# One run of value and row-sum products per attention tile, k transposes and gate ahead of it

### What is the reference?

```python
x = x + attn(layernorm(x), w_qkv, w_proj)         # 16 heads of 32, RoPE on q and k, softmax
x = x + wkv(w, u, layernorm(x), ctx)              # a scan over the 128 tokens, per feature
x = x + moe(layernorm(x), Wg, W1, W2, W3)         # 8 experts of 352, the top 2 of each token
# attn:
att = softmax(einsum('bhqd,bhkd->bhqk', q, k) * scale)
out = einsum('bhqk,bhkd->bhqd', att, v) @ w_proj
# moe: scores = x @ Wg.T; y = sum over e of w_e * (silu(x @ W1_e.T) * (x @ W2_e.T)) @ W3_e.T
```

### What does the change do?

TensorE's order within a step is changed, and nothing on the other engines. The two calls `values_at` and the call `values_01` become one function `values`, which waits for all four copies of the transposed probabilities and does all eight groups (`pv` and `sums` of r = 0 to 3). It stands directly ahead of the v projection. The k transposes move between the third and the fourth transposes of the probabilities; the gate and the transposes of kn come ahead of `values`. The number and shapes of the products are the same.

```diff
-            def values_01(t):
-                pe.wait_ge(s["pt_ok"], 4 * t + 2)
+            def values(t):
+                pe.wait_ge(s["pt_ok"], 4 * t + 4)
                 pe.wait_ge(s["v_ok"], t + 1)
-                for r in range(2):
+                for r in range(HB):
                     pv(t, r)
                     sums(t, r)
-
-            def values_at(t, r):
-                pe.wait_ge(s["pt_ok"], 4 * t + r + 1)
-                pv(t, r)
-                sums(t, r)
...
                 at(4, turn_x3)
                 at(1, lambda t: turn_prob(t, 2))
-                at(1, values_01)
+                at(0, turn_k)
                 at(1, lambda t: turn_prob(t, 3))
-                at(1, lambda t: values_at(t, 2))
-                at(0, turn_k)
                 at(4, gate)
-                at(1, lambda t: values_at(t, 3))
                 at(2, turn_kn)
+                at(1, values)
                 at(0, proj_v)
```

### What did one profiled run look like?

The page is one execution under the profiler, slowest core; times in us unless marked ns, Lnnn a source line. Parts: engine busy times, 40 slices in busy tenths (PEclk is TensorE's granted clock), DMA queues, the critical chain, the costliest instruction groups (busy, mean ns, idle before and its releaser), DMA issues.

```text
span 706.8 us, 15358 instructions
## 1 busy us (share of the span) xinstructions
PE 604.8 (86%) x4588; PEld 521.5 (74%) x4589; DVE 452.8 (64%) x895; ACT 364.5 (52%) x833; POOL 261.8 (37%) x255
## 2 busy tenths in 40 slices
PE   4679799999999999999864334999999999999981
PEld 3457578888878788888742333899999999999980
DVE  4564788889888888988877893435353554545330
ACT  4355577787887778888764201414242432424120
POOL 1221231233323123332221041456474855657521
PEclk9899899999999999999975555999999999999996
DMA  9600011110111111011411401456565757565442
GB/s 321 239 1 1 1 45 46 62 60 32 60 47 56 50 61 62 31 60 47 187 60 60 145 26 31 115 138 145 140 157 129 190 104 196 124 151 88 76 60 30
DMA packets 24398, 64.21 MB, mean 91 GB/s; under 512 B 2977, under 2 KB 2977, under 8 KB 22305
## 3 DMA queue, kind: packets, MB, share of 16 engines
q1 hardware_dynamic: 15984, 43.96, 18.0%
q0 software_dynamic: 8368, 19.67, 15.1%
HBM read 45.00 MB, written 18.61 MB: 90 GB/s over the span
## 4 chain that ended last, share of the span: by engine, by line
PE 77%; issue 9%; DVE 7%; DMA 3%; POOL 1%; ACT 1%; SPq 0%; POOLq 0%; DVEq 0%; ACTq 0%
PE qk_ps L396 11%; PE qk_ps L398 11%; PE qk_ps L397 10%; PE t L402 7%; PE vp L396 4%; PE vp L397 4%; PE vp L398 4%; PE att L482 4%; PE att L397 3%; PE att L398 3%; PE att L396 3%; PE att L487 3%; PE att L474 2%; PE qk_ps L402 2%; PE att L493 2%
## 5 line engine op out<-in xcount | busy, mean ns | idle before, releaser
L396 PE MATMUL qk_ps<-wbig,xnT_hi 128*128 (+1 forms) x424 | 156.1, 368 | 17.4 <-issue 14.3
L397 PE MATMUL qk_ps<-wbig,xnT_hi 128*128 (+1 forms) x424 | 148.7, 351 | 0.0
L398 PE MATMUL qk_ps<-wbig,xnT_lo 128*128 (+1 forms) x424 | 148.6, 350 | 0.0
L396 PEld LDWEIGHTS qk_ps<-wbig,xnT_hi 128*128 128x128 f32 x424 | 81.9, 193 | 24.7 <-issue 20.4
L398 PEld LDWEIGHTS qk_ps<-wbig,xnT_lo 128*128 128x128 f32 x424 | 81.7, 193 | 6.1
L248 POOL TENSOR_TENSOR yT<-num,rden 128x512 f32<-128x512 f32 x16 | 20.6, 1290 | 175.5 <-issue 143.2
L397 PEld LDWEIGHTS qk_ps<-wbig,xnT_hi 128*128 128x128 f32 x424 | 82.3, 194 | 4.3
L642 ACT ACTIVATE scratch<-att,nb 128x128 f32<-128x128 f32 x256 | 73.3, 392 | 1.9 <-DVE nb L848 1.7
L805 ACT ACTIVATE kT<-qk_ps 128x352 f32<-128x352 f32 x37 | 17.2, 465 | 102.2 <-PE qk_ps L398 102.2
L1170 DVE TENSOR_TENSOR qT<-qk_ps,kT 128x352 f32<-128x352 f32 x37 | 19.4, 525 | 75.9 <-ACT kT L805 75.9
L307 POOL DMA_INDIRECT y_out<-o_sb,ids_out x37 | 59.0, 1594 | 6.0 <-issue 5.7
(11 more groups left out here) (189 smaller groups left out, 1446.2 us busy)
## 6 DMA issues: line engine op xcount, KB each, us to landing
wraw<-w_moe SPq DMA_DIRECT2D x16, 1088.0 KB, 5.3
vT<-ctxT SPq DMA_DIRECT2D x16, 256.0 KB, 2.7
ctx_rows<-ctx SPq DMA_DIRECT2D x16, 256.0 KB, 2.9
y_out<-xres SPq DMA_DIRECT2D x16, 256.0 KB, 2.1
x3n_rows<-x3n SPq DMA_DIRECT2D x16, 256.0 KB, 2.0
xres<-x SPq DMA_DIRECT2D x2, 1536.0 KB, 13.8
scratch<-w_qkv SPq DMA_DIRECT2D x4, 512.0 KB, 7.2
scratch<-w_qkv SPq DMA_DIRECT2D x1, 1024.0 KB, 10.7
```

The costliest lines, as they stand in the source:

```text
L396: pe.matmul(dst, hi[:, k, :], w_hi, start=first, stop=False)
L397: pe.matmul(dst, hi[:, k, :], w_lo, start=False, stop=False)
L398: return pe.matmul(dst, lo[:, k, :], w_hi, start=False, stop=last)
```

### What were the times without the change?

| | |
|---|---|
| time, median of 3 | 708.13 us (707.13 to 708.95) |
| profiled execution: its time, its span | 708.78 us, 706.8 us |
| TensorE (PE) busy | 604.8 us, 86% of the span |
| VectorE (DVE) busy | 452.8 us, 64% |
| ScalarE (ACT) busy | 364.5 us, 52% |
| GpSimd (POOL) busy | 261.8 us, 37% |
| 100 to 340 us, inside the pipeline | PE busy 235.43 of 240.00 us, granted clock 1.00 |
| one step of the pipeline (v projection's end to the next) | 20.8 us |

### Did it help?

The edit cost 2.1% of the run time.

The changed kernel takes 722.75 us (median of four, 720.85 to 724.94) against 708.25 us before: a ratio of 1.0207, 95% interval 1.0173 to 1.0242. It is slower by 14.5 us; 5.4 were forecast, and the time lies outside the range.

The account below looks back on a forecast made before the run. The prediction took the start of the last row sums, through ScalarE and VectorE, to set the period: 0.46 us later per tile over 15 to 16 tiles, 6 to 7 us. It stated 713.5 us, range 706.5 to 718.

Parts of the forecast that it names:

- the chain from the last row sums: Attention pipeline: the start of the last sums sets the next tile's start, through ScalarE and VectorE; 0.46 us later per tile.
- a start 0.46 us later: Steady step: eighth group of the run starts at 218.65 against 218.19, because the run stands behind the kn transposes.
- the forecast's figures: Start of the run: kn ends at 216.58, its transposes take 0.66 less some overlap, so values start near 217.15.
- The switches between transposes and value products: TensorE: two returns to transposes saved, about 0.1 us each, in waits ahead of the run, giving nothing back.
- fit ahead of the kn transposes: TensorE before kn is ready at 216.58: k transposes, last probability transposes and gate all fit there; no loss counted.
- one steady step's loss by 15 to 16 tiles: Whole pipeline: 0.46 us later per tile, carried into the next tile, makes 6 to 7 us.
- The way to the other side: Steady step: kn transposes hide, ScalarE's chain has slack, TensorE alone sets the period; saves 0.2 us per tile; faster, chance 0.17.

### Why the direction was right and the size wrong

The changed kernel took 722.75 us against 708.25 before, a loss of 14.5 us. The forecast was slower, by 5.4 us.

**The cause.** The loss lies in three stages of the pipeline over the tiles: 6.8 us in its twelve steady steps, 6.0 us in its first three steps (the fill, in which the later stages have no tile yet) and 2.0 us behind the last scores (the drain), read from one profiled execution of each kernel.

In a steady step the run of value and row-sum products now stands behind the transposes of kn, which take 0.59 us of TensorE. So the last row sums start 0.60 us later, 4.92 in place of 4.32 us behind the third transposes of the probabilities. ScalarE's logarithm waits for the last sums, and from there a chain without slack (logarithm, inverse, copy of kT, VectorE's scan, scaling of o, gaps, next normalisation, low part of x) leads in 5.35 us to the next q projection, as in the kernel before (5.34). So the step grew from 20.72 to 21.31 us. This is shown: with the kn transposes alone put behind the run, the twelve steady steps took 248.42 us against 248.46 before and 255.28 in the changed kernel, and the kernel took 711.01 us. With the run left where it is and only its row sums moved ahead of its value products, the step fell to 20.78 us and the kernel took 712.25 us.

In the fill the order of the first three steps is the cause: with the old order in them and the new one behind them, the fill took 66.92 us, as before, and the kernel 716.33 us.

**What the forecast had right.** It named the chain from the last row sums, and it said that they come later because the run stands behind the transposes of kn; it gave a start 0.46 us later, and 0.60 was measured. The run started 3.36 us behind the third transposes of the probabilities where the forecast's figures give 3.28, and its groups were 0.22 us apart, not 0.215. The switches between transposes and value products that the change saves were forecast to bring nothing; the step of 20.72 us with the kn transposes behind the run, the same as before, bears this out.

That 3.28 came so near is in part luck. The forecast had the transposes of kn start when kn is ready. In the changed kernel kn was ready 2.72 us behind the third transposes of the probabilities and the gate left TensorE at 2.77 us, and with the kn transposes behind the run the run itself started at 2.77 us. So kn was there, by 0.05 us, when TensorE came to it: in the steady steps the list of waits has none for kn, and its three are all in the fill and the drain.

**The step that failed.** The forecast said that the k transposes, the last transposes of the probabilities and the gate fit ahead of the kn transposes, and multiplied one steady step's loss by 15 to 16 tiles. That reading was taken from a steady step. In the fill it does not hold: the first three tile-to-tile intervals lost 3.55, 1.35 and 1.06 us, 5.96 in all, where 0.46 us each were allowed.

- In step 1 there is no output projection and no transposes of y and x3 ahead of the k transposes, so TensorE came to them before k was there. It waited 1.54 us for GpSimd's rotation of k with the fourth transposes of the probabilities queued behind that wait, then 0.69 us for the fourth copy, and then did the run with groups 0.43 us apart instead of 0.22, at a granted clock of 0.57. In the old order the first value products filled that time. With the k transposes moved behind the run in step 1 alone, the wait for k was gone, the clock 1.00, step 1 took 16.07 us in place of 19.33 (15.78 before), and the kernel took 718.54 us.
- In steps 2 and 3 there is no gate to fill the time, and TensorE waited 0.91 and 1.05 us for kn. With the kn transposes behind the run these steps came 0.72 and 0.76 us sooner; the rest of their loss was not taken apart.

The twelve steady steps lost 6.82 us, where 0.46 us each would be 5.5. The forecast's range, up to 718, left no room for a second loss of the size of the first. Nor does its own sum give its time: 6 to 7 us on 708.13 is 714 to 715 us, and 713.5 was stated.

**Whether that is all.** With the row sums first from step 4 on and the old order ahead of it, the kernel took 709.22 us, a ratio of 1.0008 (0.9998 to 1.0018) to the kernel before. The drain was 1.95 us longer in the changed kernel's profiled execution. There the last run of products went at half rate, 374.92 - 371.98 = 2.94 us from its first group to its last:

```profile
371.98 0.63 PE L487 MATMUL att<-scratch,vh 128*32 128x128 f32 x8
...
374.92 0.67 PE L493 MATMUL att<-scratch,cst 128*32 128x128 f32 x8
```

With the old order in the fill alone the same run went at full rate, in 1.55 us, and the drain lost 0.56 us only; the two drains differ by the same 1.39 us. With the kn transposes behind the run, also at full rate, the drain lost 0.06 us. What brought the lower clock there stays open: TensorE had been idle for 1.99 and 0.80 us ahead of the slow run, and for 1.99 and 0.74 us ahead of the other. Nor is the share of the clock the same in every execution: the four of the changed kernel lay between 720.85 us, at a granted clock of 0.925 over the whole execution, and 724.94 us at 0.916.

**The way to the other side.** The forecast gave 705 us if TensorE alone set the period. It did not. In the kernel before TensorE's queue was only about 0.15 us short of the chain: with sums ahead of value products in each pair of that kernel, the step fell by 0.14 us to 20.58 us and the kernel took 705.58 us, a ratio of 0.9969 (0.9958 to 0.9980).

**The clock.** In step 1 the lower clock was granted behind TensorE's idle stretches of 1.54 and 0.69 us, and so it was in the two other kernels profiled with these two waits (row sums first, 0.52; kn transposes behind the run, 0.51; 43.9 to 47.3 us in each); groups at 0.43 and 0.22 us are the two levels, 1.2 and 2.4 GHz. The Trainium skill, "TensorE: Matmul & The Clock Gate", section "What's actually happening", says that a monitor gates the array's clock by how busy the engine has recently been, and that it is either half or full; the trace agrees, with groups twice as far apart.

### What carries over to other kernels?

When work on a busy engine is put in one run, ask which of its results another engine waits for, and put those first: row sums ahead of value products were worth 0.53 us a step in the changed kernel and 0.14 us in the kernel before, at no cost. Find the chain of waits that closes the loop from one step to the next through the other engines, and check each item moved ahead of its start; 0.6 us late there is 0.6 us a step. Read a change of order in the fill and the drain as well as in a steady step, since a wait that neighbours cover in the steady state stands bare there, and can bring the lower clock with it. And when a forecast takes one of two moments as the one that decides, read the other as well: here the gate's end and kn's readiness lay 0.05 us apart.

### What was not expected of the hardware?

- Two idle stretches of 1.54 and 0.69 us on TensorE in the fill, which was busy before them, were followed by a run at a granted clock of 0.57, which added 1.25 us: the last sums started 46.96 - 44.15 = 2.81 us behind the first values, against 1.56 us at full clock. One wait of 0.84 us at nearly the same place was followed by 1.00.
- Switching between full transposes and value products, whose output has 32 partitions, costs about 0.1 us: the next start is 0.33 us behind the last group of sums in place of 0.22. The Trainium skill, "TensorEngine Tiling (Array Packing)", section "Key Properties", says that a change of tiling mode drains the engine; the trace agrees in kind, with 0.11 us. Fewer such switches left the step at 20.72 us here.
